# Separating sums of squares from the rotation on VectorE, and reordering all units of an eight-core decoder kernel

**Profiler page.** How to read it: one execution, slowest core, us unless ns; L and a number is a source line. 1 busy time by engine, 2 the same in 40 slices (tenths; PEclk the granted TensorE clock), 3 DMA queues, 4 the chain that set the end, 5 groups by cost and what they waited for, 6 DMA issues and landing times.

```text
span 204.6 us, 4265 instructions; the slowest of 8 cores (198.2 to 204.6 us)
## 1 busy us (share of the span) xinstructions
PE 169.6 (83%) x1524; PEld 145.5 (71%) x1524; DVE 139.3 (68%) x456; ACT 110.3 (54%) x245; POOL 67.7 (33%) x66
## 2 busy tenths in 40 slices
PE   0689987889668899797877796787899798999995
PEld 0588886777446778576757575566788597799994
DVE  5503647699999786469995379994366765398553
ACT  2103640264787748982389972289741556363740
POOL 1102920279965546026584046830101201001000
PEclk9999999999996999999999999999699889999999
DMA  6999991031020000012000021000000000000000
GB/s 127 271 347 324 328 322 45 0 78 30 0 57 0 0 3 2 3 26 52 3 2 3 7 63 39 2 0 15 15 3 0 0 0 3 2 0 3 27 0 26
DMA packets 3814, 11.38 MB, mean 56 GB/s; under 512 B 465, under 2 KB 1746, under 8 KB 3410
## 3 DMA queue, kind: packets, MB, share of 16 engines
q1 hardware_dynamic: 3376, 10.79, 17.8%
q10 hardware_dynamic: 418, 0.33, 0.6%
HBM read 8.99 MB, written 0.26 MB: 45 GB/s over the span
## 4 chain that ended last, share of the span: by engine, by line
PE 37%; DVE 32%; ACT 17%; issue 7%; DMA 4%; SPq 0%; POOL 0%; DVEq 0%; ACTq 0%
PE ps L791 7%; ACT spectra L889 6%; DVE ps L987 5%; DVE t L987 5%; DVE ss L1129 5%; DMA pack_filters<-in_filters 4%; DVE peak L1147 3%; DVE pack_dft L987 3%; PE ps L565 3%; PE ps L497 3%; PE ps L494 3%; PE ps L495 2%; ACT L889 2%; ACT L925 2%; PE ps L517 2%
## 5 line engine op out<-in xcount | busy, mean ns | idle before, releaser
L1364 POOL TENSOR_TENSOR ss<-ss,neg_half 128x8 f32<-128x8 f32 x16 | 26.2, 1638 | 23.9 <-DVE ss L1133 23.5
L889 ACT ACTIVATE spectra<-ps,nm,ss 128x128 f32<-128x128 f32 x64 | 23.7, 464 | 5.0 <-DVE nm L987 5.0
L517 PE MATMUL ps<-still 128*128 128x256 f32 x136 | 21.7, 300 | 0.0
L1333 POOL TENSOR_TENSOR rs<-rs,neg_half 128x2 f32<-128x2 f32 x8 | 5.7, 718 | 45.7 <-DVE rs L987 45.6
L517 PEld LDWEIGHTS ps<-still 128*128 128x128 f32 x136 | 18.7, 198 | 0.6 <-issue 0.2
L964 ACT ACTIVATE pack_experts<-ps,pack_experts 128x256 f32<-128x256 f32 x32 | 12.7, 471 | 7.0 <-PE ps L497 7.0
L791 PE MATMUL ps<-pack_experts 128*128 128x128 f32 x128 | 15.8, 276 | 0.0
L791 PEld LDWEIGHTS ps<-pack_experts 128*128 128x128 f32 x128 | 15.1, 192 | 0.6 <-issue 0.5
L657 PE MATMUL ps<-pack_permute,spectra 128*128 128x128 f32 x64 | 10.8, 297 | 4.2 <-ACT spectra L889 4.1
L1129 DVE TENSOR_REDUCE ss<-sq 128x8 f32<-128x512 f32 x16 | 10.8, 678 | 3.3 <-ACT sq L853 3.3
L853 ACT ACTIVATE sq<-ps 128x512 f32<-128x512 f32 x16 | 9.6, 609 | 5.2 <-PE ps L490 2.7
(11 more groups left out here) (216 smaller groups left out, 486.7 us busy)
## 6 DMA issues: line engine op xcount, KB each, us to landing
pack_experts<-in_experts SPq DMA_DIRECT2D x1, 2120.0 KB, 25.9
vskew<-arena SPq DMA_DIRECT2D x14, 130.0 KB, 2.3
pack_attn<-in_attn SPq DMA_DIRECT2D x1, 1280.0 KB, 15.8
pack_ffn<-in_ffn SPq DMA_DIRECT2D x2, 601.0 KB, 18.2
pack_attn<-in_attn SPq DMA_DIRECT2D x1, 1152.0 KB, 18.9
pack_filters<-in_filters SPq DMA_DIRECT2D x1, 768.0 KB, 9.0
pack_dft<-in_dft SPq DMA_DIRECT2D x1, 704.0 KB, 10.3
pack_rope<-in_rope SPq DMA_DIRECT2D x1, 640.0 KB, 12.2
```

The costliest lines, as they stand in the source:

```text
L517: last = mm(o[:, 0:CP], still[:, 0:P], still[:, 0:CP], start=True, stop=True)
L889: last = activation(pr[g][:, par, j, :], o[:, j * FRAME:(j + 1) * FRAME], ACT.Exp, bias=nm[:, g, par, j:j + 1], scale=ss[:, ring("sim", (l ...
L1364: g_.tensor_tensor(ss[:, g4, 2, of_heads], ss[:, g4, 1, of_heads], neg_half[:, 0:HEADS], ALU.pow).then_inc(sem["rnorm"], 1)
```

**Old kernel.**

| | before |
|---|---|
| time, median of 3 (lowest to highest) | 205.04 us (204.6 to 206.82) |
| profiled execution: its own time / span of its slowest core | 206.35 us / 204.6 us (core 7) |
| spans of the 8 cores | 198.2 to 204.6 us |
| granted TensorE clock, cores 0 to 3 / core 7 | 0.991 to 1.000 / 0.975 |
| busy: PE / DVE / ACT / POOL | 169.6 / 139.3 / 110.3 / 67.7 us |
| of PE: the `warm` matmuls (136) | 21.7 us |
| chain that ended last: PE / DVE / ACT / issue / DMA | 37% / 32% / 17% / 7% / 4% |
| ACT table loads on core 7 | 9 (4 under Gelu, 3 under Exp, 1 in the gate, 1 at the start), 1283 ns each |

**Task.**

```python
x = x + hyena(layernorm(x))            # order 2: projection, FFT convolution with 256 taps, gates
def _layer(x, ...):                     # applied DEPTH = 2 times to y = layernorm(x), as the second sublayer
    h = shift_token(x)
    q, k, v = split(h @ wqkv)           # 8 heads of 64
    q = l2norm(q) * qs                  # l2norm: t / max(norm(t), 1e-12), over the 64 of a head
    k = l2norm(k) * ksc
    q, k = rotary_xpos(q, k)            # q*cos*scale + rotate_half(q)*sin*scale; k with 1/scale
    o = local_attention(q, k, v)        # windows of 64, each also looks at the window before; softmax
    x = x + o @ wo
    h = layernorm(shift_token(x)) * lg + lb
    a, g = split(h @ w1 + b1)           # 2 x 341
    return x + (a * gelu(g)) @ w2 + b2
x = x + _layer(_layer(layernorm(x)))
x = x + attention(layernorm(x))        # one head of 128, tril(scores), softmax over all 512
x = x + mixture(layernorm(x))          # 8 experts 128 -> 256 -> 128, top 2
```

**Patch.** The unit `rope` of VectorE is divided. A new unit `ssq` takes the sum over the squares and the maximum with 1e-24; `rope` keeps the four elementwise operations of the rotation. `ssq` waits for the `rnorm` that last read its quarter of the ring `ss`. The arithmetic is the same, and so is the number of `warm` units (34). The orders of all four engines and the PSUM banks are new. In the new ScalarE order both pairs of layer 0 take their Gelu units with no `ex` between them, so the engine changes its table twice less; the four loads of layer 0's two Gelu blocks become two.

```diff
--- before.py
+++ after.py
@@ -143,7 +143,7 @@
     "warm": [(n,) for n in range(WARM)], "hyT": [()], "bf": [()], "hyV": [()], "sd": [()], "hyG": [(0,), (1,)], "spec": [(0,), (1,)],
     "cvA": [(0,), (1,)], "cvB": [(0,), (1,)], "cvC": [(0,), (1,)], "cvI": [(1,)], "rope0": [()], "hyO": [()], "xadd": EACH_PAIR,
     "masks": [()], "xT": LAYER_PAIRS, "qkv": [(l, t, n) for l, t in TILES for n in (1, 0, 2)], "sq": QK_TILES, "vc": TILES,
-    "rope": QK_TILES, "rn": QK_TILES, "kr": TILES, "qkt": QK_TILES, "sim": TILES, "mx": HALVES, "ex": HALVES, "pt": HALVES,
+    "ssq": QK_TILES, "rope": QK_TILES, "rn": QK_TILES, "kr": TILES, "qkt": QK_TILES, "sim": TILES, "mx": HALVES, "ex": HALVES, "pt": HALVES,
     "av": TILES, "nrm": HALVES, "ot": TILES, "wo": TILES,
     "sh": LAYER_PAIRS, "fl": LAYER_PAIRS, "fT": LAYER_PAIRS, "w1": [(l, p, j) for l, p in LAYER_PAIRS for j in range(len(HJ))],
     "w2": LAYER_PAIRS, "add2": EACH_PAIR, "zT": [(0, 0), (1, 0), (0, 1), (1, 1)], "l1p": EACH_PAIR,
@@ -155,37 +155,37 @@
 
 PROGRAM = {
     "tensor": """
-        hyT.01 warm.2 warm.3 spec.4 hyV.56 warm.7 cvA.0 hyG.2 cvB.13 hyG.5 warm.6 spec.7 cvA.4 warm.0 cvB.16 warm.3
-        warm.7 warm.0 hyO.4 warm.1 warm.3 warm.7 warm.0 warm.6 warm.2 xT.5 warm.1 qkv.3 qkv.7 xT.4 qkv.0 qkv.6 qkv.2
...
+        warm.0 warm.1 warm.2 warm.3 warm.4 hyT.56 warm.7 warm.0 hyV.12 spec.3 cvA.4 hyG.5 cvB.70 hyG.6 spec.1 cvA.2
+        cvB.34 warm.7 warm.0 hyO.1 warm.2 warm.3 warm.7 xT.0 warm.4 warm.5 qkv.6 qkv.2 qkv.3 xT.7 qkv.1 warm.4
...
     """,
     "scalar": """
-        hyT sd spec split cvB split split split split masks split spec split split split cvB split xT sq xT sq vc sq
-        vc qkt qkt sq sq ex qkt qkt vc ex sq pt pt sq ex ex qkt qkt split pt pt sq split ex ot qkt ot qkt split ex
-        fT pt pt w1 w1 w1 ex ex xT pt vc sq ot sq vc pt sq sq ot qkt qkt qkt qkt ex fT ex pt w1 pt w1 split w1 ex ex
-        vc xT pt sq sq split pt vc sq ot sq qkt ot qkt qkt qkt ex ex fT ex w1 vc w1 w1 ex pt pt pt pt zT ot l1p ot
-        sc fT w1 zT w1 w1 exA exA gate gT exA exA zT exA l1p sc exA exA exA zT exA exA gate exA exA gT exA exA exA
-        exA
+        hyT sd spec masks cvB split split split split split spec split split split cvB xT sq sq vc xT sq split split
+        sq vc qkt vc sq qkt split qkt qkt sq ex ex pt pt ex ex sq pt pt vc qkt qkt split split sq ot ot qkt ex ex pt
+        qkt pt fT ex ex pt pt w1 ot w1 w1 ot split xT split sq sq fT vc w1 w1 sq qkt w1 qkt sq ex xT pt ex sq sq pt
+        vc vc sq qkt qkt qkt ex ex qkt pt sq ot pt vc qkt qkt ot ex ex ex pt pt pt ex fT pt w1 w1 w1 ot ot zT l1p sc
+        fT w1 w1 w1 zT exA exA zT l1p gate exA exA gT exA sc exA exA zT exA exA exA exA gate exA exA gT exA exA exA
     """,
     "vector": """
-        lnA lnA lnB lnB bf sd cvB cvC cvI cvB cvC xadd lnA xadd lnB lnA xT lnB rope rope xT rope mx rope mx rope mx
-        mx rope nrm rope mx nrm nrm nrm rope wo wo mx sh fl mx fT mx w1 w1 w1 nrm nrm w2 xT rope rope nrm nrm rope
-        wo wo rope sh mx fl mx mx fT mx w1 w1 w1 nrm w2 nrm xT rope rope nrm nrm rope rope wo wo mx sh mx fl mx mx
-        fT add2 w1 w1 w1 w2 lnA nrm lnB nrm nrm zT nrm l1p sc wo wo sh av1 fl lnA add2 fT lnB w1 zT w1 w1 gate w2
-        lnA lnB gb zT exB sc exB l1p exB av1 lnA exB lnB exB zT exB exB gate exB gb exB exB exB exB exB exB exB exB
+        lnA lnA lnB lnB bf sd cvB cvC cvI cvB cvC xadd lnA xadd lnB lnA xT lnB ssq ssq rope xT rope ssq rope rope
+        ssq mx mx ssq mx rope mx rope ssq nrm ssq rope nrm nrm nrm mx mx rope wo wo sh ssq fl mx mx fT nrm nrm nrm
+        nrm w1 w1 w1 wo wo w2 sh xT fl ssq rope fT rope w1 w1 ssq w1 rope mx ssq w2 ssq mx xT rope ssq rope rope mx
+        mx ssq nrm nrm ssq rope rope nrm nrm mx ssq mx mx wo wo sh mx fl nrm add2 nrm fT w1 w1 w1 nrm nrm w2 lnA lnB
+        wo wo zT sh l1p sc fl av1 fT lnA add2 w1 lnB w1 w1 zT w2 lnA lnB zT gate l1p sc gb exB exB av1 lnA exB lnB
+        exB zT exB exB exB gate exB gb exB exB exB exB exB exB exB exB
     """,
     "gpsimd": """
-        lnA lnA rope0 split split split split split lnA lnA rn kr split split rn rn kr rn split split split rn kr rn
-        split rn kr rn sh fl rn rn kr rn kr sh rn fl split split split split rn kr rn rn kr rn sh fl lnA sh fl lnA
+        lnA lnA rope0 split split split split split split lnA lnA rn kr split rn rn kr split rn rn split kr split rn
+        rn kr split sh rn split split fl sh fl rn kr rn rn rn kr rn kr split rn rn split kr rn sh fl lnA sh fl lnA
         lnA lnA
     """,
 }
@@ -225,7 +225,7 @@
         "hT_lo": ("xT", 1), "hn_lo": ("fT", 1), "zT_lo": ("zT", 1), "ln_step": ("lnA", 3), "y_ready": ("lnB", 1),
         "bf_step": ("bf", 2), "bf_sb": ("bf", 2), "sd_diffs": ("sd", 1), "cv_m1": ("cvB", 1), "cv_m2": ("cvB", 1),
         "cvI_step": ("cvI", 2), "cv_in": ("cvI", 1), "cvC_step": ("cvC", 4), "cv_out": ("cvC", 1), "x1": ("xadd", 1),
-        "rot": ("rope", 2), "ss": ("rope", 2), "roped": ("rope", 1), "max": ("mx", 1), "nmax": ("mx", 1),
+        "rot": ("rope", 2), "ss": ("ssq", 2), "roped": ("rope", 1), "max": ("mx", 1), "nmax": ("mx", 1),
         "rden": ("nrm", 1), "o_sb": ("nrm", 1), "wo_y": ("wo", 1), "sh_step": ("sh", 3),
         "fl_sb": ("fl", 1), "glu": ("w1", 1), "ffn_y": ("w2", 1), "x2": ("add2", 1),
         "l1v_sb": ("l1p", 1), "sc_step": ("sc", 2 * TP), "nmax1": ("sc", 1), "den1": ("av1", 1), "rden1": ("av1", 2),
@@ -1107,12 +1107,23 @@
                     if p == PAIRS - 1:
                         dve.wait_ge(sem["x1"], n_of("x1", key))
                         v.memset(vv[:, :, :, DH:], 1.0).then_inc(setup_vec, 1)
+                elif stage == "ssq":
+
+                    l, t, n = key
+                    g4, of_heads = ring("sim", (l, t), 4), slice(n * HEADS, (n + 1) * HEADS)
+                    earlier = before("sim", (l, t), 4)
+                    if earlier:
+
+                        dve.wait_ge(sem["rnorm"], n_of("rnorm", (*earlier, n)))
+                    dve.wait_ge(sem["sq_sb"], n_of("sq_sb", key))
+                    v.reduce_sum(ss[:, g4, 0, of_heads], sq[:, of_heads, :], AX).then_inc(sem["ss"], 1)
+                    dve.wait_ge(sem["ss"], n_of("ss", key, 1))
+                    v.tensor_scalar(ss[:, g4, 1, of_heads], ss[:, g4, 0, of_heads], 1e-24, None, ALU.max).then_inc(sem["ss"], 1)
                 elif stage == "rope":
 
                     l, t, n = key
                     g, g4 = ring("sim", (l, t)), ring("sim", (l, t), 4)
                     H = DH // 2
-                    of_heads = slice(n * HEADS, (n + 1) * HEADS)
                     wide = lambda table, width: table.unsqueeze(1).to_broadcast([P, HEADS, width])
                     if t == 0 and n:
 
@@ -1126,11 +1137,8 @@
                         dve.wait_ge(sem["ot_ps"], n_of("ot_ps", earlier))
                     dve.wait_ge(sem["sq_sb"], n_of("sq_sb", key))
                     o = bank("qkv", key, "o").rearrange("p (h d) -> p h d", h=HEADS)
-                    v.reduce_sum(ss[:, g4, 0, of_heads], sq[:, of_heads, :], AX).then_inc(sem["ss"], 1)
                     tt(t2[g][:, n, :, 0:H], o[:, :, H:DH], wide(rope_s[l][:, t, n, 0:H], H), ALU.mult)
                     tt(t2[g][:, n, :, H:DH], o[:, :, 0:H], wide(rope_s[l][:, t, n, H:DH], H), ALU.mult).then_inc(sem["rot"], 1)
-                    dve.wait_ge(sem["ss"], n_of("ss", key, 1))
-                    v.tensor_scalar(ss[:, g4, 1, of_heads], ss[:, g4, 0, of_heads], 1e-24, None, ALU.max).then_inc(sem["ss"], 1)
                     dve.wait_ge(sem["rot"], n_of("rot", key, 1))
                     tt(o, o, wide(rope_c[l][:, t, n, :], DH), ALU.mult).then_inc(sem["rot"], 1)
                     dve.wait_ge(sem["rot"], n_of("rot", key, 2))
```

More of the change, by code:

```diff
@@ L157 @@
     "tensor": """
-        hyT.01 warm.2 warm.3 spec.4 hyV.56 warm.7 cvA.0 hyG.2 cvB.13 hyG.5 warm.6 spec.7 cvA.4 warm.0 cvB.16 warm.3
-        warm.7 warm.0 hyO.4 warm.1 warm.3 warm.7 warm.0 warm.6 warm.2 xT.5 warm.1 qkv.3 qkv.7 xT.4 qkv.0 qkv.6 qkv.2
-        qkv.1 warm.5 warm.0 qkt.3 warm.5 qkt.1 qkv.0 sim.53 qkv.7 qkv.4 qkv.1 qkt.6 qkt.2 pt.5 sim.62 pt.4 qkv.3
-        av.05 pt.4 qkt.6 qkt.7 pt.2 sim.06 av.74 ot.2 qkt.1 ot.5 wo.7 wo.0 qkt.4 sh.2 pt.1 sim.53 warm.7 fT.0 qkv.4
-        pt.6 w1.2 w1.7 w1.0 av.16 w2.2 warm.7 xT.0 pt.1 pt.5 qkv.6 ot.2 qkv.7 qkv.3 warm.1 qkv.0 qkv.4 warm.2 av.13
@@ L163 @@
[L163 to L167, removed]
@@ L168 @@
-        exB.1 exB.6 exA.0 exB.5 exB.2 zT.4 exB.7 gate.3 exA.0 exA.1 exA.6 exA.4 exB.5 exB.2 gT.3 exA.0 gb.1 exB.6
-        exA.4 exA.7 exB.3 exB.0 exA.1 exB.5 exB.2 exB.6 warm.4
+        warm.0 warm.1 warm.2 warm.3 warm.4 hyT.56 warm.7 warm.0 hyV.12 spec.3 cvA.4 hyG.5 cvB.70 hyG.6 spec.1 cvA.2
+        cvB.34 warm.7 warm.0 hyO.1 warm.2 warm.3 warm.7 xT.0 warm.4 warm.5 qkv.6 qkv.2 qkv.3 xT.7 qkv.1 warm.4
+        warm.5 qkv.0 qkv.3 qkv.4 warm.5 qkv.6 qkt.7 qkv.3 warm.5 qkt.2 sim.75 qkv.3 qkt.2 qkt.1 sim.02 qkv.1 pt.7
@@ new lines @@
```

(10 more changed lines are left out.)

**Predicted.** Bound between about 39 and 164 us by a chain of short steps between ScalarE, VectorE and TensorE, no engine full; 205.04 - 2.56 (loads) - 0.8 (earlier sums) + 1.3 (bare latencies) - 1.0 (orders) = 202.0 us, range 198.3 to 206.3.

**Effect.** Run time went down by 7.3%.

The kernel after takes 190.38 us (median of 4 runs, 189.51 to 190.76), the kernel before 204.82 us (median of 4, 204.53 to 206.82; one more run than in the table further up). The ratio is 0.927, with a 95% interval of 0.920 to 0.934: 7.3% faster, where 1.5% was forecast, and outside the range (198.3 to 206.3 us).

The account below looks back on a forecast made before the run.

Parts of the forecast that it names:

- What bounds the kernel: Between about 39 and 164 us: a chain of short steps between ScalarE, VectorE and TensorE, not one full engine.
- I allow 1.0 us, which no row fixes: New orders of the units: they should fill some of the gaps, saving 1.0 us.
- The two table loads: ScalarE, layer 0's Gelu blocks: two loads of 1.28 us go, saving 2.56 us, nearly all on the path.
- The division: VectorE's rotation, sums made a unit of their own: 0.8 us saved by earlier sums, 1.3 us added by bare latencies.
- earlier sums: GpSimd gets the sums about 0.7 us earlier, so k's scaling and row maxima begin sooner: 0.8 us saved for 16 units.
- The added term: VectorE: maximum right behind its sum and rotation steps stand bare, 0.08 us for each of 16 units, 1.3 us added.
- The head: Ahead of the chain, before about 39 us: bound by the filters' load and the convolution; no term in the sum.
- The strongest way to the other side: Layer 1's first tile waits for the second pair's feed-forward: some 4 us over the loads' gain, 206.5 us; slower 0.14.

**Why the prediction was wrong.**

**Main cause.** The gain comes from the new orders of the units, because units that were needed late no longer stand ahead, on the same engine, of units that others wait for. Times on a core are counted here from its first cast of hT, the transposed input that opens layer 0. Two places account for nearly all. The first: with the new order only from layer 0's last tile on, and sums and rotation in one unit as before, the kernel took 0.955 of the time before (-9.2 us), and a core at full clock spent 7.6 us less behind its first cast, of which the two table loads are 1.6 us as measured in the new order and 2.56 us at most. In the traces, that tile's exponentials had stood behind the first pair's Gelu block, and its output behind rotations of layer 1, though the second half of layer 1 waits for it. The second: with only the new head (all that stands ahead of layer 0) the kernel took 0.982 of the time (-3.6 us), and with only the old head put back into the new kernel it lost 3.2 us. In the traces, on five of eight cores ScalarE's copy of the second filter's spectrum had stood behind a cast that waits for weights; on the slowest core it waited for TensorE, which had stood behind a wait for the filters. The division of the rotation gives the rest, 2.0 to 2.8 us on a core.

**What bounds the kernel** was read rightly: a chain of short steps between three engines, with no engine full. VectorE's busy time stayed (139.22 and 139.05 us on core 1) and its idle time fell by 11.2 us. The step that failed is what followed from it. If waiting is what fills the layers, the order of units is the first thing to price, and it was the last: "I allow 1.0 us, which no row fixes". It measured 5.0 to 6.0 us behind the head (7.6 less the loads) and 3.2 to 3.6 in the head. The rows were there: VectorE's waits for ScalarE's Gelu, hT cast and squares came to 15.4 us on core 1, and the chain of before had ScalarE at 17%.

**The two table loads, priced at 2.56 us "nearly all on the path".** Put back into the new kernel without moving anything (one exponential of one column, unread, between the two Gelu blocks), they cost 1.6 us on two cores at clock 1.000. That a load lay on the chain of before, as all four of layer 0's did, doesn't mean that its removal returns it in full; what these two cost in the old order was not measured apart. The Trainium skill, "ScalarE: Activation LUTs", section "What ACT_TABLE_LOAD costs", gives 1283 ns for the load, and this case's trace agrees (1283 ns for each). The page adds a drain of some 1380 ns to each switch. In the trace of that run the first load starts 0.02 us behind the end of the Gelu before it (79.09 + 0.84 to 79.95), and the exponential 0.02 us behind the end of the load (79.95 + 1.28 to 81.25). Two switches would be an estimated 5.3 us by the page's figures, where 1.6 were measured.

**The division, priced at -0.8 for earlier sums and +1.3 for bare latencies, so +0.5 net.** Undone in the new kernel it cost 2.0 to 2.8 us on a core and 3.0 to 3.6 us of the time, so the sign was wrong. The added term was about right. It was 0.08 us for each of 16 units, which no row gave; beside the kernel with the division undone, VectorE was busy 0.6 us longer, and stood idle 1.1 us (0.5 ahead of the maximum, 0.3 ahead of each of two kinds of rotation step) where it had not: 1.7 us in all. What was mis-sized is the saving, which outweighs this, and not by 0.8 us. Which wait the division shortens is not settled: in the undivided kernel VectorE waited 2.7 us for casts of hT and 1.8 us for the scores, with the division 1.2 us for the casts. That a smaller unit can be placed more freely fits, and was not tested by itself.

**The head was not priced at all.** It was named as bound by the load of the filters and the convolution, and taken as fixed. In the profile of before the cores differ by 3.4 us at their first cast already (34.39 us on core 1, 37.79 on core 7), and the time is the slowest core's. With the new order and the old head the cores ended between 188.7 and 193.5 us, with the new head between 186.1 and 187.5.

**The strongest way to the other side** was that both Gelu blocks between the exponentials would leave layer 1 short for 4 us more than the loads give back. Its 206.5 us don't come out of the terms: with 4 us in place of the -2.56 they give 208.5. The first exponentials of layer 1 do come later, counted from the first cast (66.3 us on core 1, 65.1 before). But the second cast of layer 1, which opens it for the second pair, comes 11.1 us earlier (9.8 counted from the first cast), and layer 1's second pair fills the place.

**What stays open.** On core 1 the stretch from the second cast of layer 1 to the end takes 86.3 us before and 86.0 after, and 87.0 with the new order from layer 0's last tile on. So behind the first cast the gain is all made ahead of that cast (77.5 us before, 67.7 after), which fits the last tile as the cause. It isn't proved by it: at that cast the kernel before had 16 of the 16 exponentials of layer 1's first pair behind it and the kernel after 4, so the new order of what follows does more in the same 86 us. The one run that had only the stretch between new took 219.91 us, in part since one of its products was sent to a PSUM bank in use (TensorE waited 2.98 us for it), so the order up to that cast and the order behind it were never priced apart. Nor were ScalarE's and TensorE's parts of the head.

**What to carry to other kernels.**

Where each engine runs its units in order, look for the unit that most of the later work waits for, here the last tile of a layer, and ask of each engine what stands ahead of it in the queue; a cast of weights that waits for a transfer must not stand ahead of a copy that is ready. When a change has new orders and its small parts add up to 1 or 2%, price the idle time of the busiest engine by what ends it, and give the range that width. And where each core runs alone and the slowest sets the time, compare the cores at the first milestones: here they differed by 3.4 us at the first cast, and the slowest core waited for something else there (TensorE) than the others did (a cast of weights).

**What the runs showed of the hardware.**

The same matmuls ran at half rate early in the old head. TensorE before, core 7, the sixteen matmuls of the first and of the second spectrum:

```profile
10.79 3.78 PE L565 MATMUL ps<-pack_filters 128*128 128x128 f32 x16 [1.33 <-DMA pack_filters<-in_filters]
...
24.67 1.95 PE L565 MATMUL ps<-pack_filters 128*128 128x128 f32 x16
```

TensorE had stood idle for its first 6.0 us there, and again 1.33 us just before. With five `warm` units at the start, where it had nothing else to do, the first sixteen took 1.95 us on the same core of the kernel after. The granted clock reads 1.00 from 0 to 20 us in both, so the rows give the rate and not its cause. The Trainium skill, "TensorE: Matmul & The Clock Gate", section "What's actually happening", says that the default state is throttled and that activity releases the throttle; the halved rate agrees with the two levels of 1.2 and 2.4 GHz, but the granted clock in the records does not show it here. Later in a kernel it does: in the run with TensorE's new head alone, core 7 stood 2.67 us in a wait, the granted clock then read 0.50 from 24 to 30 us, and eight matmuls took 2.05 us that took 1.13 us on a core at 1.00.
